# Another written order for all engines of a decoder kernel, with 24 instead of 19 products of constants on TensorE

## The chip, the cores and the metric

The kernel runs on the 8 cores of one Trainium2 chip. Each core computes one of 8 samples, and no core waits for another. The time is that of the slowest core, in device microseconds (us), one execution of the whole program. TensorE is called PE in the profile, VectorE DVE, ScalarE ACT, GpSimd POOL and the engine that issues most transfers SP.

## The reference

Two decoder layers on `x` of 256 tokens by 128 features per core, with a context `ctx` of the same size. After each of six blocks the result is added to `x` and normalized over the features:

```python
x = _layernorm(x + _L0_attn_ref(x, ...))        # 64 heads of 64; k and q relu; kv per token
x = _layernorm(x + _L0_xattn_ref(x, ctx, ctx, ...))  # 16 heads of 8, softmax over 256 keys
x = _layernorm(x + _L0_ffn_ref(x, ...))         # 8 experts of 256, top 2
x = _layernorm(x + _L1_attn_ref(x, ...))        # conv, gated delta rule over 256 tokens, 4 heads
x = _layernorm(x + _L1_xattn_ref(ctx, ctx, x, ...))  # elu features, prefix sums
x = _layernorm(x + _L1_ffn_ref(x, ...))         # 8 experts of 256 and a shared one, top 2
```

All of it is float32.

## The kernel before, in words

Every stage is written as Python generators, one per engine and strand of work. A generator issues a few instructions up to its next `yield`; such a piece is called a step here. The strands are F (the projections and the outer products of the first attention), X (the context's keys, values, prefix sums and small constants), W0 and W1 (the output projection, for tokens 0 to 127 and 128 to 255), C0 and C1 (cross attention and the first experts), D and Z (the convolution, gates, q, k and v of the delta rule; Z is the side that ends in the gate), S0 and S1 (the delta rule itself, in 6 levels of 64 by 64 products), T0 and T1 (its output, the fifth block and the last experts) and H. The digit is the half of the tokens. "C0.11" is the eleventh step of C0 on the engine in question.

`run` (line 1685) takes the strands of one engine and the text `ORDER[engine]` (lines 112 to 143) and issues the steps in just that order: `C0:2 W1:1` is two steps of C0, then one of W1. Each engine runs its own list in order and stops at the first instruction whose semaphore is not yet there, whatever stands behind it. SP's list is written out by hand (line 1698 on): the weights for k, for q and v, the context, the constants in pieces (`small_sb`), `wo_sb`, `x_in`, and the last two pieces of `small_sb`; then the two layers' expert weights, when their places are free.

H is on PE alone (`h_pe`, line 1452). A step of it is one product of 128x128 constants with 128x256 constants into a PSUM bank that nobody uses at that point. Nobody reads the result and nobody waits for it; it only keeps PE at work. `spare_bank` (line 1426) looks up which bank is free from how many steps of each strand are done, so it follows any order.

Float32 products appear in the profile as two records each (a group "x64" of the projections is 32 products, two steps of F).

Steps that the prediction speaks of, all in strand functions that the change leaves alone:
- F on PE (`f_pe`, line 446): 16 steps for k, then v0, the sum of k, q0, v1, q1, ... v7, q7, then ten steps "out" (five for each half of the tokens). v goes to banks 0 and 1 of `front` and is drained by ACT (two copies), q goes to banks 2 and 3 and is drained by DVE (line 184). The ten out steps are drained by DVE and by ACT and POOL in turn. The first out step waits until all of v and q is drained.
- X: on PE the keys (waits for `prep` and the context), the values, the prefix inputs, the product `wd`. On ACT the copy of the keys to `kpad` (the third X step on PE waits for it), an Exp, and `neg_a`, which waits for the last two pieces of `small_sb`. On DVE the prefix sums (lines 184, 178, 187, 196).
- W on PE: four steps of 64 records and a small fold that waits for ACT's copy `osum`. DVE's normalization of the half follows.
- C on PE: the transpose of the normalized half (C.1), q (C.2), eight steps of scores, which DVE reduces to maxima (line 190, four times 1.2 us per half), the transpose of the maxima (C.11), scores again, and so on up to the experts.
- S and T on PE: see `s_pe` (line 1224) and `t_pe` (line 1459).

Of the kernel before, what the change touches and what calls it, by code (L numbers as in the profile page):

```python
# [110 lines left out]

ORDER = {
    "pe": """
        F:21 H:1 F:2 H:1 F:2 X:1 F:2 H:1 X:1 F:1 H:1 F:1 X:1 F:6 X:1 F:1 H:1 F:3 H:1 F:1 W0:1 F:2 W0:1 F:1 W0:2 W1:1
        W0:1 W1:1 C0:2 W1:1 C0:3 W1:1 C0:2 W1:1 C0:3 C1:2 C0:1 C1:2 C0:1 C1:1 C0:3 C1:1 C0:3 C1:1 C0:1 C1:1 C0:1
        C1:1 C0:7 C1:1 C0:2 C1:1 C0:1 C1:5 C0:1 C1:3 C0:1 H:1 C1:4 C0:1 C1:3 C0:2 C1:1 C0:1 C1:2 C0:1 C1:2 C0:1 C1:1
        C0:2 C1:1 C0:1 C1:1 C0:1 C1:1 C0:2 C1:1 C0:1 C1:3 C0:1 C1:1 C0:2 C1:2 C0:1 C1:4 C0:2 C1:2 C0:1 C1:4 C0:1
        C1:1 D:2 H:1 S1:1 H:1 S0:2 S1:1 S0:1 S1:1 S0:1 H:1 S0:1 H:1 S1:2 S0:4 S1:1 S0:1 S1:1 S0:2 S1:2 S0:2 S1:2
        S0:1 S1:1 S0:3 S1:1 S0:2 S1:1 S0:2 S1:2 S0:1 S1:1 S0:1 S1:1 S0:1 S1:3 S0:1 S1:1 H:1 S0:1 S1:2 S0:1 H:1 S0:1
        S1:3 T0:2 S1:1 T0:1 S1:1 H:1 S1:1 T0:1 H:1 T0:1 H:1 T0:1 H:2 T1:3 T0:4 T1:2 T0:3 T1:1 T0:1 H:1 T0:2 T1:1  # L120
        T0:1 T1:3 T0:3 T1:2 T0:4 T1:2 T0:2 T1:2 T0:1 T1:2 T0:1 T1:2 T0:1 T1:1 T0:1 T1:1 T0:1 T1:2 T0:1 T1:2 T0:2
        T1:5 T0:3 T1:3 T0:1 T1:3 T0:1 T1:1 T0:1 T1:2
    """,
    "act": """
        F:4 X:1 F:3 X:1 F:3 X:1 F:2 W0:1 C0:1 W1:1 C1:1 C0:6 C1:2 C0:1 C1:2 C0:1 C1:2 C0:4 C1:1 C0:1 C1:1 C0:2 C1:4
        C0:1 C1:2 C0:1 C1:3 C0:1 C1:1 D:4 Z:1 D:3 Z:1 S1:1 S0:2 S1:1 Z:1 S0:3 S1:2 S0:1 Z:1 S0:1 S1:2 S0:3 S1:1 S0:1
        S1:1 S0:1 S1:4 T0:3 T1:1 T0:1 T1:1 T0:2 T1:1 T0:1 T1:1 T0:5 T1:1 T0:2 T1:2 T0:1 T1:1 T0:1 T1:1 T0:1 T1:1
        T0:1 T1:2 T0:1 T1:3 T0:2 T1:3 T0:2 T1:1 T0:1 T1:1 T0:1 T1:3 T0:2 T1:1 T0:1 T1:4
    """,
    "dve": """  # L130
        F:22 X:2 F:1 X:3 F:1 X:1 F:3 X:1 F:5 X:1 F:6 X:1 F:13 W0:5 C0:3 W1:5 C0:2 C1:1 C0:1 C1:5 C0:9 C1:2 C0:2 C1:2
        C0:2 C1:1 C0:1 C1:1 C0:1 C1:1 C0:1 C1:6 C0:2 C1:2 C0:2 C1:2 C0:1 C1:1 C0:2 C1:1 C0:1 C1:1 C0:1 C1:1 C0:1
        C1:4 C0:1 C1:1 C0:1 C1:2 C0:1 C1:1 D:19 S1:1 S0:2 S1:1 S0:4 S1:3 S0:1 S1:1 S0:1 S1:1 S0:1 S1:1 S0:3 S1:2
        S0:2 S1:2 S0:2 S1:1 S0:1 S1:1 S0:1 S1:1 S0:3 S1:1 T0:2 S1:2 T0:2 S1:2 T0:3 S1:1 T0:2 S1:1 T1:1 T0:1 T1:1
        T0:2 T1:1 T0:1 T1:1 T0:4 T1:4 T0:3 T1:1 T0:2 T1:1 T0:3 T1:1 T0:2 T1:2 T0:1 T1:3 T0:1 T1:1 T0:5 T1:1 T0:1
        T1:14 T0:1 T1:1 T0:2 T1:1 T0:4 T1:2 T0:1 T1:1 T0:1 T1:6 T0:3 T1:1 T0:2 T1:5 T0:3 T1:1 T0:1 T1:1 T0:1 T1:3
        T0:1 T1:1
    """,
    "pool": """
        F:1 X:1 F:5 W0:1 W1:1 C1:1 C0:2 C1:1 C0:1 C1:1 Z:6 S0:3 S1:1 Z:1 S1:1 S0:1 S1:2 S0:1 Z:1 S0:1 S1:1 Z:1 S0:1  # L140
        Z:1 S1:1 Z:1 T0:2 T1:1 T0:1 T1:2 T0:1 T1:1 T0:1 T1:1
    """,
}

# [1734 lines left out]
```

How the kernel before makes its waits and increments, by code:

```python
    def wait_ge(self, semaphore, value):  # L156
        if self.held is not None:
            self.raw.wait_ge(*self.held)
        self.held = semaphore, value
# [1 line left out]
    def holding(self, ins):  # L162
        if self.held is not None:
            ins._wait_ge(*self.held)
            self.held = None
        return ins
# [279 lines left out]
        def f_pe():  # L446
            for n, use in enumerate(uses):
                kind = use[0]
                double = fd[f_banks(use)[0] // 2]
                yield
                for b in f_banks(use):
                    k = last_of(n, b)
                    if k is not None and by_act(uses[k]):
                        pe.wait_ge(sem["front_act_drained"], act_drains[k + 1])
                    elif k is not None:
                        pe.wait_ge(sem["front_dve_drained"], dve_drains[k + 1])
                if kind == "k":
                    m = use[1]
                    if m == 0:
                        pe.wait_ge(sem["xT_loaded"], 16)
                    if m % (KU // K_CHUNKS) == 0:
                        pe.wait_ge(sem[f"wk_loaded{m // (KU // K_CHUNKS)}"], 16)
                    for k in range(2):
# [3 lines left out]
                    m = use[1]  # L467
                    if kind == "v":
                        pe.wait_ge(sem[f"qv_loaded{m % QV_SEMS}"], 16 * (m // QV_SEMS + 1))
                    w = "kqv".index(kind)
# [22 lines left out]
        def f_act():  # L493
# [3 lines left out]
                if kind == "v":  # L497
                    yield
                    act.wait_ge(sem["front_filled"], n + 1)
                    m = use[1]
```

## Time and profile before

| what | value |
|---|---|
| median of 2 runs | 250.32 us (250.28 to 250.36) |
| the profiled execution | 249.01 us |
| its span, slowest core (7) | 247.5 us, granted clock 0.920 |
| spans of all eight cores | 240.7 to 247.5 us |
| PE, DVE, ACT, POOL busy | 209.4, 126.1, 77.4, 42.7 us |
| HBM read | 19.48 MB |

The profiled execution took 1.5 us more than its slowest core's span, and 1.3 us less than the median. PE is busy for 85% of the span and no other engine for more than 51%. "Granted clock" is the share of TensorE's full speed (2.4 GHz) that it had; 0.5 is the lower of its two levels (1.2 GHz), and a value between is a mixture of both in time.

### The profile page before, as it was taken

To read this page: it belongs to the slowest core of one execution; us is meant where nothing else is said; L and a number is where in the kernel's file an instruction comes from. 1 tells how busy PE (TensorE), PEld (TensorE's weight loads), DVE (VectorE), ACT (ScalarE), POOL (GpSimd) and SP (SyncE) were. 2 spreads that over 40 slices of the span, in tenths; PEclk is the share of its full clock that TensorE was granted. 3 is DMA by queue.
4 is the path that set the end of the run, shared out by engine and by line. 5 is a ranking of instruction groups with operands and counts; after the bars stand their busy time and mean duration, and the time that the engine had idled before them with its cause. 6 is when DMAs were issued, how large, how long until landed. Compare 5 with 4: busy or idle time off the path is not lost.

```text
span 247.5 us, 7080 instructions; the slowest of 8 cores (240.7 to 247.5 us)
## 1 busy us (share of the span) xinstructions
PE 209.4 (85%) x3042; PEld 176.9 (71%) x3042; DVE 126.1 (51%) x365; ACT 77.4 (31%) x205; POOL 42.7 (17%) x57
## 2 busy tenths in 40 slices
...
GB/s 141 247 301 282 292 224 225 221 180 75 3 3 5 3 5 3 164 172 9 1 3 104 244 291 1 0 0 3 4 5 0 4 0 0 0 4 0 4 0 21
DMA packets 8655, 20.07 MB, mean 81 GB/s; under 512 B 688, under 2 KB 1584, under 8 KB 8112
## 3 DMA queue, kind: packets, MB, share of 16 engines
...
HBM read 19.48 MB, written 0.13 MB: 79 GB/s over the span
## 4 chain that ended last, share of the span: by engine, by line
PE 72%; DVE 13%; ACT 6%; issue 4%; POOL 2%; DMA 2%; POOLq 0%; DVEq 0%; ACTq 0%
PE front L169 42%; PE back L169 27%; DVE shared_sb L190 2%; ACT big_sb L175 2%; DVE big_sb L184 2%; PE back L172 2%; DMA x_inT<-in_xT 2%; DVE big_sb L178 1%; POOL mv L178 1%; DVE o_sb L178 1%; ACT L404 1%; PE front L172 1%; ACT wo_sb L175 1%; DVE res L184 1%; ACT shared_sb L175 1%
## 5 line engine op out<-in xcount | busy, mean ns | idle before, releaser
L169 PE MATMUL front<-x_inT,big_sb 128*64 128x128 f32 (+1 forms) x576 | 46.3, 291 | 7.8 <-DMA x_inT<-in_xT 5.1
L169 PEld LDWEIGHTS front<-x_inT,big_sb 128*64 128x64 f32 (+1 forms) x576 | 41.6, 146 | 12.7 <-DMA big_sb<-in_w_qkv 5.4
L178 POOL TENSOR_TENSOR mv<-mv,mhalf 128x1 f32<-128x1 f32 x12 | 6.5, 547 | 100.7 <-DVE mv L181 100.6
L169 PE MATMUL back<-big_sb 64*64 64x64 f32 (+4 forms) x306 | 21.2, 251 | 1.9 <-ACT big_sb L175 1.6
L169 PEld LDWEIGHTS back<-big_sb 64*64 64x64 f32 (+2 forms) x306 | 18.0, 158 | 3.9 <-ACT big_sb L175 1.9
L175 ACT ACTIVATE big_sb<-front 128x512 f32<-128x512 f32 (+1 forms) x10 | 5.6, 561 | 42.6 <-PE front L169 42.6
L184 DVE SCALAR_TENSOR_TENSOR big_sb<-front,ksum 128x1024 f32<-128x1024 f32 x8 | 9.8, 1219 | 15.1 <-PE front L169 15.1
L169 PE MATMUL back<-xT_pad,big_sb 128*128 128x128 f32 x112 | 16.9, 285 | 0.0
L169 PE MATMUL front<-wo_sb 64*64 64x64 f32 (+3 forms) x264 | 15.2, 239 | 1.4 <-DVE wo_sb L178 1.2
L169 PE MATMUL front<-xT_pad,big_sb 128*128 128x128 f32 x112 | 15.8, 276 | 0.0
L169 PEld LDWEIGHTS back<-xT_pad,big_sb 128*128 128x128 f32 x112 | 14.7, 197 | 0.6 <-issue 0.4
L169 PEld LDWEIGHTS front<-wo_sb 64*64 64x64 f32 (+2 forms) x264 | 13.1, 148 | 2.8 <-DVE wo_sb L178 1.5
L169 PE MATMUL back<-small_sb 128*128 128x256 f32 x32 | 14.4, 549 | 0.0
L169 PEld LDWEIGHTS front<-xT_pad,big_sb 128*128 128x128 f32 x112 | 14.0, 192 | 0.1
L175 ACT ACTIVATE wo_sb<-front,small_sb 128x128 f32<-128x128 f32 x36 | 11.3, 367 | 7.7 <-PE front L169 7.6
L184 DVE SCALAR_TENSOR_TENSOR stage_sb<-front,stage_sb 128x512 f32<-128x512 f32 x15 | 10.4, 692 | 4.0 <-PE front L169 4.0
L169 PE MATMUL front<-big_sb,wo_sb 128*128 128x128 f32 (+1 forms) x76 | 12.1, 284 | 0.1
L175 ACT ACTIVATE big_sb<-back 128x128 f32<-128x128 f32 (+4 forms) x16 | 4.9, 316 | 18.5 <-PE back L169 15.0
L169 PEld LDWEIGHTS front<-big_sb,wo_sb 128*128 128x128 f32 x76 | 10.0, 191 | 0.7 <-ACT wo_sb L175 0.3
L178 POOL TENSOR_TENSOR x_in<-x_in,small_sb 128x256 f32<-128x256 f32 x1 | 0.7, 729 | 55.5 <-DMA x_in<-in_x 55.5
L175 ACT ACTIVATE stage_sb<-front 128x924 f32<-128x924 f32 (+1 forms) x4 | 3.6, 888 | 19.5 <-PE front L169 19.5
L169 PE MATMUL front<-shared_sb,big_sb 64*64 64x66 f32 x256 | 6.4, 249 | 3.4 <-DVE o_sb L178 1.9
...
## 6 DMA issues: line engine op xcount, KB each, us to landing
...
probsT<-in_prep SPq DMA_DIRECT2D x1, 608.0 KB, 12.9
...
```

What stands on the lines that cost most here:

```text
L169: return self.holding(self.raw.matmul(*args, **kwargs))
L172: return self.holding(self.raw.transpose(*args))
L175: return self.holding(self.raw.activation(*args, **kwargs))
L178: return self.holding(self.raw.tensor_tensor(*args))
L184: return self.holding(self.raw.scalar_tensor_tensor(*args))
L190: return self.holding(self.raw.tensor_reduce(*args, **kwargs))
L404: act.raw.preload_act_table_set(names[0])
```

## The change

Only the four texts in `ORDER` change. No step, instruction, transfer, tile or semaphore is another; on DVE, ACT and POOL the same steps stand in another order, on PE too, and PE has 24 steps of H where it had 19. SP's list stays. One line of each of the PE texts:

```diff
-        F:21 H:1 F:2 H:1 F:2 X:1 F:2 H:1 X:1 F:1 H:1 F:1 X:1 F:6 X:1 F:1 H:1 F:3 H:1 F:1 W0:1 F:2 W0:1 F:1 W0:2 W1:1
+        F:23 X:1 F:3 X:1 F:3 X:1 F:4 X:1 F:5 H:1 F:2 W0:1 F:2 W0:2 F:1 W0:1 W1:2 W0:1 W1:2 C0:3 W1:1 C0:2 H:1 C0:3
```

and of ACT:

```diff
-        F:4 X:1 F:3 X:1 F:3 X:1 F:2 W0:1 C0:1 W1:1 C1:1 C0:6 C1:2 C0:1 C1:2 C0:1 C1:2 C0:4 C1:1 C0:1 C1:1 C0:2 C1:4
+        F:6 X:1 F:1 X:2 F:5 W0:1 C0:1 W1:1 C1:1 C0:4 C1:1 C0:1 C1:1 C0:1 C1:2 C0:1 C1:2 C0:3 C1:1 C0:1 C1:3 C0:2
```

Where the steps of H stand on PE: six in F before, one after; one in C before, eight after; two between D and S0.2 before, one after; two among the levels of S before (after S0.4 and S0.5), five after (behind S0.6, S1.5, S0.14, S0.18 and S0.24); two near the end of S in both; six before and seven after from there to the last experts. On DVE the first prefix sums change places: before, X.3, X.4 and X.5 (the sums) stood between the drains of q5 and q6 and X.6 between those of q6 and q7; now X.3 and X.4 stand between q5 and q6, X.5 between q6 and q7, and X.6 behind q7.

ACT, end of F's projections. `big_sb<-front` and `shared_sb<-front` are the two copies of one v, `kpad` the keys, `probsT<-probsT` the Exp, `stage_sb<-front` an out step. Before:

```order
L175 ACTIVATE big_sb<-front 128x64x8 [waits front_filled]
L175 ACTIVATE shared_sb<-front 128x64x8
L175 ACTIVATE probsT<-probsT 128x256 [waits x_dve]
L175 ACTIVATE big_sb<-front 128x64x8 [waits front_filled]
L175 ACTIVATE shared_sb<-front 128x64x8
L175 ACTIVATE stage_sb<-front 128x924 [waits front_filled]
L175 ACTIVATE stage_sb<-front 128x2x396 [waits front_filled]
L175 ACTIVATE neg_a<-small_sb 128x4 [waits small_loaded0,small_loaded1]
```

and now:

```order
L174 ACTIVATE kpad<-back,small_sb 128x256 [waits middle_loaded,x_psum]
L174 ACTIVATE kpad<-back,small_sb 128x256 x3
L174 ACTIVATE big_sb<-front 128x64x8 [waits front_filled]
L174 ACTIVATE shared_sb<-front 128x64x8
L174 ACTIVATE probsT<-probsT 128x256 [waits x_dve]
L174 ACTIVATE neg_a<-small_sb 128x4 [waits small_loaded0,small_loaded1]
L174 ACTIVATE big_sb<-front 128x64x8 [waits front_filled]
L174 ACTIVATE shared_sb<-front 128x64x8
L174 ACTIVATE stage_sb<-front 128x924 [waits front_filled]
```

`neg_a` with its wait for `small_sb` stood behind the last v and two out steps; it now stands ahead of the last v. The keys' copy, which stood behind v3, now stands behind v5.

PE, from the output projection to the cross attention's scores. `front<-wo_sb,big_sb` is W1, the products with `osum` are the folds of W0 (`back`) and W1 (`front`), L172 and L171 the transpose C.1, `xT_pad,small_sb` C.2, `kpad,qpad` the scores of C0. Before:

```order
L169 MATMUL back<-osum,small_sb 64x128 [waits osum_ready_0]
L169 MATMUL back<-osum,small_sb 64x128
L169 MATMUL front<-wo_sb,big_sb 64x128 x32
L172 MATMUL back<-small_sb,res 128x128 [waits x_dve,normed_0]
L169 MATMUL back<-xT_pad,small_sb 128x128 [waits xT_ready_0]
L169 MATMUL back<-xT_pad,small_sb 128x128 x3
L169 MATMUL front<-wo_sb,big_sb 64x128 x32
L169 MATMUL back<-kpad,qpad 128x256 [waits cross_dve_0]
L169 MATMUL back<-kpad,qpad 128x256 x5
L169 MATMUL front<-wo_sb,big_sb 64x128 x32
L169 MATMUL back<-kpad,qpad 128x256 x2
```

and now:

```order
L168 MATMUL back<-osum,small_sb 64x128 [waits osum_ready_0]
L168 MATMUL back<-osum,small_sb 64x128
L168 MATMUL front<-wo_sb,big_sb 64x128 x64
L171 MATMUL back<-small_sb,res 128x128 [waits x_dve,normed_0]
L168 MATMUL back<-xT_pad,small_sb 128x128 [waits xT_ready_0]
L168 MATMUL back<-xT_pad,small_sb 128x128 x3
L168 MATMUL back<-kpad,qpad 128x256 [waits cross_dve_0]
L168 MATMUL back<-kpad,qpad 128x256
L168 MATMUL front<-osum,small_sb 64x128 [waits osum_ready_1]
L168 MATMUL front<-osum,small_sb 64x128
L168 MATMUL back<-kpad,qpad 128x256 x4
L168 MATMUL front<-small_sb 128x256
```

All of W1 now stands ahead of C0's first step, and the fold of W1 in the midst of C0's first scores.

PE, from the end of S1 to the start of T1. `back<-wd_sb,big_sb` is T0.3, `front<-wo_sb 64x48` and `128x48` are S1.28 to S1.30, `back<-small_sb 128x256` is H. Before:

```order
L169 MATMUL front<-wo_sb 64x48 [waits u_ready_1]
L169 MATMUL front<-wo_sb 64x48 x3
L169 MATMUL back<-wd_sb,big_sb 128x128 [waits tail_act_0]
L169 MATMUL back<-wd_sb,big_sb 128x128
L169 MATMUL front<-wo_sb 64x48 [waits u_ready_1]
L169 MATMUL front<-wo_sb 64x48 x3
L169 MATMUL back<-small_sb 128x256
L169 MATMUL front<-wo_sb 128x48 [waits u_ready_1]
L169 MATMUL front<-wo_sb 128x48 x3
L172 MATMUL back<-small_sb,res 128x128 [waits normed_0]
```

and now:

```order
L168 MATMUL front<-wo_sb 64x48 [waits u_ready_1]
L168 MATMUL front<-wo_sb 64x48 x3
L168 MATMUL back<-small_sb 128x256
L168 MATMUL back<-wd_sb,big_sb 128x128 [waits tail_act_0]
L168 MATMUL back<-wd_sb,big_sb 128x128
L168 MATMUL front<-wo_sb 64x48 [waits u_ready_1]
L168 MATMUL front<-wo_sb 64x48 x3
L168 MATMUL back<-small_sb 128x256
L168 MATMUL front<-wo_sb 128x48 [waits u_ready_1]
L168 MATMUL front<-wo_sb 128x48 x3
L168 MATMUL back<-small_sb 128x256
L171 MATMUL back<-small_sb,res 128x128 [waits normed_0]
```

Two steps of H are new here, one ahead of T0.3 and one ahead of T0.4.

## Rows read from the trace of the kernel before

**Rows 1.** The cores view: span and mean granted clock.
```profile
core 4: 240.7 us, clock 0.943
core 5: 243.5 us, clock 0.917
...
core 7: 247.5 us, clock 0.920
```

**Rows 2.** The windows view, core 7: columns as in rows 8, the third last is the clock.
```profile
25.20:58.70 33.50, 31.59 (x473) 28.29 (x474) 11.96 (x15) 9.61 (x19) 0.73 (x1) 1.00 0.96 221
...
170.70:186.40 15.70, 15.59 (x438) 15.06 (x434) 7.10 (x21) 4.86 (x19) 9.19 (x12) 0.90 0.02 5
194.20:209.20 15.00, 13.97 (x55) 10.71 (x55) 6.16 (x23) 1.99 (x8) 2.10 (x3) 0.55 0.00 1
218.30:242.70 24.40, 23.63 (x204) 22.84 (x203) 17.40 (x68) 18.05 (x55) 0.00 (x0) 1.00 0.01 2
```

**Rows 3.** The chain that ended last: by engine, then from 25 us on (start, us, what).
```profile
PE 72%; DVE 13%; ACT 6%; issue 4%; POOL 2%; DMA 2%; POOLq 0%; DVEq 0%; ACTq 0%
...
25.24 5.46 PE front L169 x96
30.70 0.63 PE back L169 x2
```

**Rows 4.** The line of the `prep` transfer and that of the last piece of `small_sb`.
```profile
L1712 SPq DMA_DIRECT2D probsT<-in_prep x1: 782/782/782, 22.4 to 22.4; - x1
...
DMA to landing us min/median/max: 12.9/12.9/12.9
...
L1721 SPq DMA_DIRECT2D small_sb<-in_small x1: 429/429/429, 31.6 to 31.6; - x1
...
DMA to landing us min/median/max: 27.4/27.4/27.4
```

**Rows 5.** The timeline, 53 to 76 us: start, us, what, idle time before and its releaser.
```profile
57.37 0.60 ACT L175 ACTIVATE shared_sb<-front 128x512 f32<-128x512 f32 x1
...
58.69 1.97 PE L169 MATMUL front<-x_inT,big_sb 128*64 128x128 f32 x32 [1.87 <-DVE big_sb L184]
...
61.98 1.87 PE L169 MATMUL front<-big_sb 64*64 64x66 f32 x112 [1.31 <-DVE big_sb L184]
...
72.76 1.22 PE L169 MATMUL back<-small_sb 128*128 128x256 f32 x2
...
75.58 1.98 PE L169 MATMUL back<-wo_sb,o_sb 64*64 64x128 f32 x64
```

**Rows 6.** The timeline, 99 to 105 us, C0's maxima on DVE and the transpose C0.11.
```profile
102.53 2.35 DVE L190 TENSOR_REDUCE shared_sb<-back 128x4 f32<-128x1024 f32 x2
...
104.94 0.66 PE L172 MATMUL back<-small_sb,shared_sb 128*128 128x128 f32 x4 [0.41 <-DVE shared_sb L190]
```

**Rows 7.** The timeline on PE, 194 to 203 us.
```profile
195.23 1.09 PE L169 MATMUL front<-wo_sb 64*64 64x48 f32 x8
196.24 1.52 PE L169 MATMUL back<-wd_sb,big_sb 128*128 128x128 f32 x4
...
201.53 1.06 PE L169 MATMUL back<-small_sb 128*128 128x256 f32 x2
```

**Rows 8.** The windows view of cores 4 and 5, 202 to 210 us.
```profile
core 4: us, PE busy (x) PEld busy (x) DVE busy (x) ACT busy (x) POOL busy (x), PEclk, DMA share, GB/s
...
202.00:210.00 8.00, 6.07 (x43) 4.97 (x43) 6.31 (x32) 4.94 (x14) 1.46 (x3) 1.00 0.00 0
...
core 5: us, PE busy (x) PEld busy (x) DVE busy (x) ACT busy (x) POOL busy (x), PEclk, DMA share, GB/s
...
202.00:210.00 8.00, 6.96 (x30) 6.04 (x30) 3.99 (x21) 2.34 (x10) 0.54 (x1) 0.50 0.00 0
```

**Rows 9.** The timeline on PE, 170 to 174 and 184 us, weight loads of S at either clock.
```profile
170.63 2.96 PEld L169 LDWEIGHTS back<-big_sb 64*64 64x64 f32 x48
...
184.30 1.42 PEld L169 LDWEIGHTS front<-wo_sb 64*64 64x64 f32 x40
```

More of the change, by code:

```diff
@@ new lines @@
+        H:1 C0:1 H:1 C1:1 C0:1 C1:1 C0:1 H:1 C1:1 C0:2 C1:2 C0:5 C1:2 C0:1 C1:2 C0:8 C1:1 C0:1 C1:1 C0:1 C1:2 H:1
+        C1:5 H:1 C1:1 C0:1 C1:4 C0:1 C1:3 C0:1 C1:1 H:1 C1:2 C0:1 C1:1 C0:2 C1:1 C0:1 C1:1 C0:3 H:1 C1:4 C0:1 C1:1
+        C0:1 C1:1 C0:1 C1:1 C0:1 C1:2 C0:1 C1:5 C0:7 C1:5 C0:1 C1:2 C0:1 D:2 S0:1 H:1 S0:2 S1:2 S0:2 S1:1 S0:1 H:1
+        S0:3 S1:2 H:1 S0:2 S1:2 S0:1 S1:2 S0:1 S1:1 S0:1 H:1 S1:1 S0:1 S1:1 S0:1 S1:1 S0:1 S1:2 S0:1 H:1 S0:4 S1:2
+        S0:2 H:1 S0:1 S1:2 S0:1 S1:2 S0:1 S1:1 H:1 S0:1 H:1 S1:2 S0:1 S1:3 H:1 T0:2 S1:1 H:1 T0:1 S1:1 H:1 S1:1 H:1
@@ L123 @@
+        T0:2 H:1 T0:1 T1:1 H:1 T1:1 H:1 T1:1 T0:4 T1:1 T0:1 T1:1 T0:3 T1:1 T0:4 T1:1 T0:3 T1:3 T0:2 T1:3 T0:4 T1:1
+        T0:3 T1:6 T0:1 T1:3 T0:1 T1:3 T0:2 T1:5 T0:3 T1:3 T0:1 T1:3 T0:2 T1:3
     """,
     "act": """
-        F:4 X:1 F:3 X:1 F:3 X:1 F:2 W0:1 C0:1 W1:1 C1:1 C0:6 C1:2 C0:1 C1:2 C0:1 C1:2 C0:4 C1:1 C0:1 C1:1 C0:2 C1:4
-        C0:1 C1:2 C0:1 C1:3 C0:1 C1:1 D:4 Z:1 D:3 Z:1 S1:1 S0:2 S1:1 Z:1 S0:3 S1:2 S0:1 Z:1 S0:1 S1:2 S0:3 S1:1 S0:1
-        S1:1 S0:1 S1:4 T0:3 T1:1 T0:1 T1:1 T0:2 T1:1 T0:1 T1:1 T0:5 T1:1 T0:2 T1:2 T0:1 T1:1 T0:1 T1:1 T0:1 T1:1
@@ L128 @@
-        T0:1 T1:2 T0:1 T1:3 T0:2 T1:3 T0:2 T1:1 T0:1 T1:1 T0:1 T1:3 T0:2 T1:1 T0:1 T1:4
+        F:6 X:1 F:1 X:2 F:5 W0:1 C0:1 W1:1 C1:1 C0:4 C1:1 C0:1 C1:1 C0:1 C1:2 C0:1 C1:2 C0:3 C1:1 C0:1 C1:3 C0:2
+        C1:3 C0:1 C1:1 C0:2 C1:2 C0:1 C1:1 C0:1 C1:1 D:6 Z:1 D:1 Z:1 S0:2 S1:1 Z:1 S1:1 S0:4 S1:2 S0:1 S1:2 S0:1
+        S1:1 S0:1 Z:1 S0:1 S1:1 S0:2 S1:4 T0:2 T1:1 T0:2 T1:1 T0:3 T1:1 T0:1 T1:1 T0:6 T1:1 T0:3 T1:3 T0:1 T1:1 T0:1
+        T1:2 T0:1 T1:1 T0:1 T1:3 T0:1 T1:4 T0:2 T1:2 T0:1 T1:2 T0:2 T1:1 T0:1 T1:4
@@ L129 @@
     """,
     "dve": """
[L131 to L135, printed above, removed]
```

21 lines of the change are left out of this document (9 added, 12 removed).

## The prediction

> **What bounds the kernel now.** I read the views in this order. The chain that ended last [rows 3] is for 72% of the span work of PE, with DVE at 13% and ACT at 6% and little that waits for transfers: PE's list is what has to get shorter or fuller. The windows by stage [rows 2] say where. From 25 to 59 us PE is at work for 31.6 of 33.5 us at full clock, in the levels of the delta rule (170.7 to 186.4) for 15.6 of 15.7, in the last experts for 23.6 of 24.4. An instruction more there costs its full length. From 194 to 209 PE looks as busy (14.0 of 15.0), but at a granted clock of 0.55, near the lower of the two levels (1.2 GHz): much of this busy time is slow work, not much work. The timeline then gives the waits: PE stands 1.9 and 1.3 us for DVE before q7 and before the first out step [rows 5], and for DVE's maxima before C0.11 [rows 6]. Last, the eight cores run one program and need 240.7 to 247.5 us [rows 1], and the clock is where they part, as shown below. Only the slowest counts.
>
> **The change part by part.** I follow by how much the new order is ahead of the old one at five places.
>
> *F up to W0.* Six H become one. Each costs 0.63 us at full clock [rows 3], and four of them stood among the projections, where PE never waits: 2.5 us less. Three things take from this. The first X step moves up to behind q2. PE gets there at 25.24 + 5.46 = 30.7, and after v2 and q2 (a piece of F takes 5.46 / 3 = 1.82) at 34.3; `prep` lands at 22.4 + 12.9 = 35.3 [rows 4], so PE waits 1.0. The copy of the keys on ACT now stands behind v5, and by the same counting the third X step waits for it for some 0.9 (an estimate). And ACT's `neg_a` now stands ahead of v7: it waits for the last piece of `small_sb`, which lands at 31.6 + 27.4 = 59.0 [rows 4], and the copies of v7 end only some 1.1 later (two of 0.60 that overlap, the row at 57.37 in [rows 5]), with `neg_a` itself about 60.3. What is queued behind it on ACT is v7 and all out steps, and PE's first out step waits for v7. DVE in turn is quicker: the prefix sums no longer stand before q6, so the waits of 1.9 and 1.3 [rows 5] would end earlier, with q7 drained at about 59.3. The later of the two decides: the first out step at 60.4 instead of 61.98, 1.6 ahead. In the out steps the H of 1.22 us ahead of the sixth one goes ([rows 5], the row at 72.76; the clock was down), and DVE's copy of `wd` moves behind a drain that PE waits for, some 0.4 (an estimate): W0.1 starts at 72.4 instead of 75.58 [rows 5], 3.2 ahead. Bounds: 0 (if what stands behind ACT's new wait lets the out steps slip) to 4.5.
>
> *W and the first scores.* C0.1 now stands behind all four pieces of W1, two more than before, at 1.98 each as W0's [rows 5]: 4.0 later, so C0's first half starts 0.8 behind the old order. But no W1 stands between C0's scores any more, and DVE gets them at once. Its four maxima are 4.9 us of work (two are 2.35 [rows 6]); the first starts as late as before, the second 1.2 earlier, the normalization of the second half still stands between the second and the third. I get C0.11 at 103.9 instead of 104.94 [rows 6]: 1.0 ahead. Of the 3.2 the greater part is lost here, since PE has no other work to give the gaps. Bounds: 3 ahead (if the second half, whose W1 ends 6 us earlier, leads from here on) to 1 behind.
>
> *C, D and up to the first levels of S.* Eight H now stand in C where one did, at full clock 4.4 us more of PE. I cost them at nothing: each stands at a step that waits for DVE, ACT or POOL (the waits before C0.11 in [rows 6] are of that kind), and that waiting hides them. If the cover is gone, they cost 0.6 each. Their number and the unknown gaps are worth 2 us either way; I take 0, still 1.0 ahead.
>
> *The levels of S.* The two H behind S0.4 and S0.5 go. They ran at the lower clock, 1.06 to 1.22 each as in [rows 7] and [rows 5], 2.4 us together, on the way to S0.6. But four H (behind S1.5, S0.14, S0.18 and S0.24) come into a stretch in which PE has no gap [rows 2]: 4 x 0.63 = 2.5. Besides, DVE and POOL now serve the first half before the second, which helps S0 and delays S1 by about a microsecond, and S1 ends last. Net 0, between 2.5 less and 2.5 more; still 1.0 ahead.
>
> *From S to the last experts.* Two more H stand on the way of T0, ahead of T0.3 and ahead of T0.4: 1.06 us each at the lower clock (the H at 201.53 in [rows 7]), 0.6 at full. Against that stands the clock. Cores 4 and 5 have nearly the same busy times until 202; then one has 1.00 and the other 0.50 [rows 8], and they end at 240.7 and 243.5 [rows 1]. So 8 us at the lower level cost 2.8 us here. On core 7 the products of eight records between 195 and 199 take 1.09, and T0.3 1.52 [rows 7]; the clock came back after the last two of the old H, which stood side by side. The new order has six H between S1.27 and T0.7, the first ahead of T0.1, where the old one had five from 198.7 on. I take it that the clock returns one such stretch earlier on the slowest core: 2.8 less, 1.2 more for the two H, 1.6 less. Bounds: 2.1 more (the clock as before) to 4.4 less (two stretches at full clock).
>
> The Trainium skill says in "TensorE: Matmul & The Clock Gate", Part 4, that transposes do not count as activity for the clock. By that rule the H and not T's transposes must bring it back; it would leave the term where it is.
>
> *The last experts.* The H ahead of T0.15 goes: 0.4 of its 0.63. The rest of that stage has the same products and the same number of table loads on ACT, in other turns.
>
> The sum: -1.0 + 0 + 0 - 1.6 - 0.4 = -3.0 us. The profiled execution took 249.01, so 246.0; it was 1.3 below the median of the runs, 250.32, which gives 247.3.
>
> The same page, Part 1, has a rule against this change: when three or more cores of a die run dense products, the clock falls to 13/16, so every product added would slow its neighbours. The rows do not bear it out: 1.00 with PE at work for 94% of 33.5 us, and 1.00 in the last experts with 97% [rows 2], with eight cores at work. By the rule the levels of S alone, 15.1 us of weight loads, would need 3.5 us more; by the rows nothing.
>
> **The rivals.**
>
> *More than 2% faster (26%).* The clock stays up over both stretches of 8 us: 4.4 less instead of 1.6, and the front keeps 2 or 3 us of its lead, since the second half of the tokens has its W1 done early and fills the gaps of the first: 250.3 - 3 - 4.4 - 0.4 = 242.5 to 244.5. For it speaks that core 4 had the clock back at 202 even with the old order [rows 8]; against it that PE has nothing to do for 1 to 2 us before T0.1 and one H of 0.63 fills little of it.
>
> *No gain (20%).* The lead of the front is eaten up by C0.1's later place and by the second half in S, and the two H ahead of T0.3 and T0.4 run at the lower clock: -1.0 + 1.0 + 2.1 - 0.4 = +1.7, so 249 to 252.
>
> *The change doesn't do what it says (in the last case).* The added H don't move the clock at all, because it falls in the gap before them and rises by the other work. That is the same time, 1 us around 250.3.
>
> *More than 2% slower (9%).* One mechanism: the levels of S start at the lower clock and stay there. The new order has no H ahead of S0.6, and the old two ran just before the clock came back. Weight loads take 2.96 us / 48 = 62 ns at the lower level and 1.42 / 40 = 36 at the full one [rows 9]; for all 438 records [rows 2] that is 11.4 us, and 250.3 - 3 + 11.4 = 258.7. It makes the kernel 2% slower from some 310 records (8 us) at the lower level on.
>
> **How the numbers follow.** 45% for the forecast, with its own range of 245.5 to 249.0; 26, 20 and 9% for the others. The low end, 242.8, is the fast rival's; the high end, 252.5, holds the whole of "no gain" and the start of the slow one. A measurement can tell about 2% (5 us) from no change. Under 245.3 lies the fast rival, over 255.3 only the slow one: 0.26, 0.66 and 0.08.
>
> **What would show it.** In the profile after: no record of H between 25 and 60 us; ACT idle before `neg_a` for a transfer until about 59, and PE's first out step at 60 to 61; W0.1 at 72 to 73; C0.11 at 103 to 105; eight H from C on with no change of PE's busy time beyond their own length; the window from W1's end to the last experts at a clock above 0.7 instead of 0.55. The forecast is wrong if the first out step comes before 59 or after 62, if the levels of S run below 0.8 of the clock or take over 17 us, or if the clock after S is again near 0.5 on the slowest core.

## The result, and the profile after

The new order is slower: 261.51 us median of the kernel after, 1.038 times the kernel before, with a 95% interval of 1.030 to 1.046. The forecast was 247.3 us, with a range of 242.8 to 252.5. Its executions scatter more than those of before in the same comparison (257.5 to 277.4 us beside 246.9 to 250.5, median 248.37), and the profiled one, 257.75 us, is near their lower end. Nearly all kernels here, the one before too, have executions in which the cores of one die show a lower clock and take some per cent longer; medians and lists below hold them, ratios and their intervals leave them out, and where fewer than two others were left there is no ratio.

The cores view of the kernel after: no core is spared. Before, the same three took 244.0, 240.7 and 247.5.

```profile
core 2: 247.3 us, clock 0.953
...
core 4: 254.4 us, clock 0.916
...
core 7: 256.2 us, clock 0.904
```

The chain that ended last, by engine. It answers to [rows 3]: PE has 63% of it instead of 72, and transfers have 11% instead of 2. The second line is the chain by line, and names the transfer of `prep`, `probsT<-in_prep`, 6%.

```profile
PE 63%; DVE 11%; DMA 11%; ACT 7%; issue 4%; SPq 3%; POOL 1%; POOLq 0%; DVEq 0%; ACTq 0%
PE front L168 33%; PE back L168 27%; DMA probsT<-in_prep 6%; DMA big_sb<-in_w_qkv 5%; DVE shared_sb L189 2%; ACT big_sb L174 2%; ACT L403 2%; PE back L171 2%; SPq L1708 1%; DVE big_sb L183 1%; SPq L1702 1%; DVE o_sb L177 1%; PE front L171 1%; POOL mv L177 1%; DVE big_sb L177 1%
```

The timeline of PE after, core 7, answering to [rows 5]. The columns are start, us, what, and in brackets the idle time ahead and its releaser.

```profile
25.11 8.95 PE L168 MATMUL front<-x_inT,big_sb 128*64 128x128 f32 x160 [0.77 <-DVE ksum L180]
37.77 3.75 PE L168 MATMUL back<-probsT 128*128 128x256 f32 x8 [3.72 <-DMA probsT<-in_prep]
41.46 6.31 PE L168 MATMUL front<-x_inT,big_sb 128*64 128x128 f32 x96
...
65.37 1.87 PE L168 MATMUL front<-big_sb 64*64 64x66 f32 x112 [0.54 <-DVE big_sb L183]
68.88 1.64 PE L168 MATMUL front<-big_sb 64*64 64x66 f32 x96 [1.64 <-DVE o_sb L177]
...
79.37 3.69 PE L168 MATMUL back<-wo_sb,o_sb 64*64 64x128 f32 x64
...
99.90 0.33 PE L171 MATMUL back<-small_sb,res 128*128 128x128 f32 x1
...
113.64 1.06 PE L171 MATMUL back<-small_sb,shared_sb 128*128 128x128 f32 x4
```

PE is done with q2 at 34.06 and then stands still for 3.72 us. The eight records of the keys then take 3.75 us; in the old order, without a wait, they took 1.99 in the row below. The next 96 records take 6.31 instead of the 5.46 of [rows 3]. The first out step starts at 65.37 instead of 61.98, W0.1 at 79.37 instead of 75.58, C0.1 at 99.90 instead of 92.04 and C0.11 at 113.64 instead of 104.94. From there the distance hardly changes: 8.7 us at C0.11, 8.8 at PE's last product (251.8 instead of 243.0).

The timeline of PE before, core 7: the keys in their old place.

```profile
39.18 1.99 PE L169 MATMUL back<-probsT 128*128 128x256 f32 x8
```

The transfer itself, from the view of the tile: after, core 7, and before, core 5. The answering row of before's core 7 is in [rows 4] (12.9).

```profile
L1711 SPq DMA_DIRECT2D probsT<-in_prep x1: 1808/1808/1808, 22.9 to 22.9; - x1
...
DMA to landing us min/median/max: 8.8/11.8/14.7
```

```profile
L1712 SPq DMA_DIRECT2D probsT<-in_prep x1: 2073/2073/2073, 22.5 to 22.5; - x1
...
DMA to landing us min/median/max: 9.2/12.3/15.4
```

The longest of the three numbers is `prep` (the shortest is the context). It lands at 22.9 + 14.7 = 37.6 after. On the eight cores of before it took 12.4 to 15.4; on core 5 it landed at 37.9, and PE came to the keys at 38.47. The old order had 0.6 us to spare there, with two H and the steps v3 and q3 as cover.

The windows view after, core 7: us, busy time of PE, PEld, DVE, ACT and POOL, then the clock, the share of the DMA engines and GB/s. The row at 178.50 answers to the one at 170.70 in [rows 2] and the row at 202.39 to the one at 194.20. The last row holds the whole stage behind it, of which [rows 2] has only the part from 218.3 us on.

```profile
37.77:65.37 27.60, 25.55 (x340) 22.48 (x341) 8.85 (x13) 7.36 (x16) 0.72 (x1) 0.90 0.66 162
65.37:79.37 14.00, 9.09 (x371) 7.92 (x371) 8.92 (x22) 1.77 (x2) 4.96 (x2) 0.81 0.01 2
79.37:99.90 20.53, 19.96 (x661) 18.91 (x661) 4.81 (x15) 2.16 (x3) 7.85 (x8) 0.88 0.02 5
99.90:113.64 13.74, 11.96 (x65) 7.01 (x61) 6.77 (x10) 0.83 (x3) 1.43 (x3) 0.80 0.59 153
178.50:194.10 15.60, 15.60 (x403) 13.70 (x401) 7.68 (x21) 4.30 (x17) 11.54 (x16) 1.00 0.01 4
202.39:218.18 15.79, 14.39 (x58) 10.82 (x58) 6.00 (x23) 2.09 (x8) 2.10 (x3) 0.57 0.00 0
218.18:251.80 33.62, 30.97 (x255) 29.14 (x255) 23.84 (x103) 23.96 (x72) 1.86 (x4) 1.00 0.01 1
```

Before, PE had the full clock from 25 to 59 us [rows 2]; now it is 0.90 over the stretch behind the wait, and stays below 1 up to C0.11. Of the prediction's own signs of being wrong two came: the first out step at 65.37, later than 62, and a clock of 0.57 behind S on the slowest core, where it had forecast more than 0.7. The third did not: the levels of S took 15.6 us at 1.00.

Since the clock scatters from core to core, one core shows too little. The table has the median over the eight cores of each profiled execution, from PE's timeline of every core: "to out" from its first product for k to the first out step, "out" from there to W0.1, "W" to C0.1, "C" to C0.11, "C to D" to D's first product with 259 columns, "to S" to the first 64x64 product of S, "S" to T0.1, "T" to T0.12, "end" to PE's last product. In brackets stands the range where it is wide. "To S" holds D. The parts are medians each, so their sum need not be the median of the whole.

| kernel | to out | out | W | C | C to D | to S | S | T | end |
|---|---|---|---|---|---|---|---|---|---|
| before | 56.4 | 13.0 | 16.0 | 13.1 | 44.5 | 16.0 | 25.8 (25.1-27.7) | 14.3 (12.6-15.0) | 34.7 |
| after | 58.9 | 13.5 | 20.4 | 13.0 (11.6-14.0) | 45.6 | 15.5 | 27.5 | 14.2 (11.2-16.7) | 33.6 |
| after_keys_back | 55.4 (53.2-58.9) | 13.9 | 20.2 | 13.0 | 46.1 | 15.5 | 27.9 | 16.1 | 33.6 |
| prep_earlier | 53.6 | 13.6 | 20.1 | 12.3 | 45.6 | 15.5 | 28.1 | 16.5 | 33.6 |
| w1_back | 55.0 (54.4-60.0) | 13.7 | 16.2 | 13.8 | 45.3 | 15.5 | 27.8 | 16.1 | 33.6 |
| after_c_without_h | 56.7 (54.0-60.9) | 13.6 | 19.9 | 11.9 | 45.2 | 15.5 | 27.5 | 13.5 | 33.6 |
| front_after_rest_before | 59.8 (54.7-64.8) | 13.4 | 20.2 | 13.5 | 46.2 | 16.5 | 26.4 | 13.6 | 33.8 |
| before_keys_early | 57.9 (55.3-64.4) | 12.5 | 15.9 | 12.9 | 44.9 | 16.2 | 27.1 | 14.3 | 33.8 |
| rest_after_less_h | 56.9 | 12.8 | 15.8 | 13.0 | 44.5 | 15.5 | 25.6 | 12.7 (11.2-17.0) | 33.6 |
| t_without_h | 56.7 | 13.1 | 16.5 | 13.0 | 44.7 | 15.5 | 25.5 | 13.8 (13.0-14.6) | 35.3 |

After against before this is +2.5 to the first out step, +4.4 in W, +1.1 in C to D, +1.7 in S and -1.1 at the end; the whole, from the first product for k to the last product, is 242.5 instead of 234.3 us in the median, 8.2 more.

One execution is a small sample of the wait. Four of these kernels share all that is issued up to W0.1: after, w1_back, after_c_without_h and front_after_rest_before. Their "to out" is 58.9, 55.0, 56.7 and 59.8. Core by core they agree. On 11 of their 32 cores PE waits less than 1.7 us for `prep`, the keys take 1.96 to 1.99 us, and the first out step starts at 58.8 to 60.8. On the other 21 PE waits 2.1 to 6.7 us, the keys take 3.0 to 3.8 on all but one, and the first out step starts at 61.7 to 69.9.

### The profile page after: what moved, and what is told of

Read it like the earlier page. It is cut to its first block, busy times and chain, and to the rows that moved or that the text cites. A ratio compares the mean times of both kernels' runs of the same rounds, so it can differ in the third digit from the quotient of the medians.

```text
span 256.2 us, 7100 instructions; the slowest of 8 cores (247.3 to 256.2 us)
## 1 busy us (share of the span) xinstructions
PE 215.8 (84%) x3052; PEld 181.4 (71%) x3052; DVE 124.5 (49%) x365; ACT 76.0 (30%) x205; POOL 41.7 (16%) x57
## 4 chain that ended last, share of the span: by engine, by line
PE 63%; DVE 11%; DMA 11%; ACT 7%; issue 4%; SPq 3%; POOL 1%; POOLq 0%; DVEq 0%; ACTq 0%
PE front L168 33%; PE back L168 27%; DMA probsT<-in_prep 6%; DMA big_sb<-in_w_qkv 5%; DVE shared_sb L189 2%; ACT big_sb L174 2%; ACT L403 2%; PE back L171 2%; SPq L1708 1%; DVE big_sb L183 1%; SPq L1702 1%; DVE o_sb L177 1%; PE front L171 1%; POOL mv L177 1%; DVE big_sb L177 1%
## 5 line engine op out<-in xcount | busy, mean ns | idle before, releaser
L168 PE MATMUL front<-x_inT,big_sb 128*64 128x128 f32 (+1 forms) x576 | 46.2, 293 | 7.9 <-DMA x_inT<-in_xT 5.6
L168 PEld LDWEIGHTS front<-x_inT,big_sb 128*64 128x64 f32 (+1 forms) x576 | 42.1, 148 | 12.3 <-DMA big_sb<-in_w_qkv 5.9
L168 PE MATMUL back<-big_sb 64*64 64x64 f32 (+4 forms) x306 | 20.2, 238 | 2.4 <-ACT big_sb L174 2.4
L168 PEld LDWEIGHTS back<-big_sb 64*64 64x64 f32 (+2 forms) x306 | 16.7, 144 | 5.5 <-issue 2.2
L168 PE MATMUL back<-xT_pad,big_sb 128*128 128x128 f32 x112 | 16.2, 277 | 0.0
L168 PE MATMUL front<-wo_sb 64*64 64x64 f32 (+3 forms) x264 | 14.3, 235 | 1.2 <-DVE wo_sb L177 1.2
L168 PEld LDWEIGHTS back<-xT_pad,big_sb 128*128 128x128 f32 x112 | 14.3, 193 | 0.2 <-ACT shared_sb L174 0.2
L168 PEld LDWEIGHTS front<-wo_sb 64*64 64x64 f32 (+2 forms) x264 | 12.3, 144 | 2.8 <-DVE wo_sb L177 1.5
L168 PEld LDWEIGHTS front<-xT_pad,big_sb 128*128 128x128 f32 x112 | 13.9, 192 | 0.0
L168 PE MATMUL back<-small_sb 128*128 128x256 f32 x32 | 13.7, 518 | 0.0
L168 PE MATMUL front<-big_sb,wo_sb 128*128 128x128 f32 (+1 forms) x76 | 11.9, 283 | 0.1
L168 PE MATMUL back<-wo_sb,o_sb 64*64 64x128 f32 x256 | 9.7, 308 | 0.1
L168 PE MATMUL back<-probsT 128*128 128x256 f32 (+2 forms) x20 | 6.4, 464 | 3.7 <-DMA probsT<-in_prep 3.7
## 6 DMA issues: line engine op xcount, KB each, us to landing
probsT<-in_prep SPq DMA_DIRECT2D x1, 608.0 KB, 14.7
small_sb<-in_small SPq DMA_DIRECT2D x1, 548.0 KB, 11.6
```

What stands on the lines that cost most here:

```text
L168: return self.holding(self.raw.matmul(*args, **kwargs))
```

## The experiments

**The keys, three ways.** In *after_keys_back* PE's first X step stands behind q3 again.

```diff
-        F:23 X:1 F:3 X:1 F:3 X:1
+        F:25 X:1 F:1 X:1 F:3 X:1
```

> The kernel after with one edit on PE: the first X step (the keys, which wait for `prep`) stands behind q3 again, as in the kernel before, all else as after. Theory A (the moved step makes the loss: PE waits 3.7 us for `prep`, the clock falls behind that wait, and the second half of the loss, in the output projection, hangs on it too): W0.1 at 75 to 77 instead of 79.4 on the slowest core, the median within 2 us of the kernel before, 247 to 251. Theory B (only the wait and the slow products behind it hang on the step, 3.4 us; the slow clock in the output projection comes from the H that were taken out of the outer products): W0.1 at 75 to 76, but its 64 records still take 3.7 us instead of 2.0, C0.1 4 us behind before, median 253 to 257. Theory C (other engines' orders make the loss): no gain over after, about 260.

Measured: 254.0 to 267.1 us in four executions (no ratio), beside 250.32 of before. "To out" falls from 58.9 to 55.4, which by itself shows little, as w1_back has 55.0 with the front of after. W stays at 20.2 and C at 13.0, so theory A is out as the whole. So is B's cause: W has the clock at 1.00 on seven of the eight cores (the windows of each core) and still takes 20.2. The loss there is in the order.

*before_keys_early* is the reverse: the kernel before with the keys behind q2, the H behind them.

> The kernel before with one edit on PE: the first X step stands behind q2, as after; the H that stood between q2 and v3 now stands behind it. Theory A: PE waits 2 to 4 us for `prep`, the clock falls to its lower level behind the wait, first out step at 65 instead of 62, and the median rises by 6 us or more, 255 or above. Theory B: the wait and the slow products cost 3 to 4 us, the rest keeps its clock thanks to the H in the outer products: 251 to 253. Theory C: within 1 us of before.

Measured: 254.55 us, 1.020 times before (1.008 to 1.033), between the two theories. PE's timeline of cores 2 and 7 shows why one number doesn't do: on the first it waits 2.09 us and goes on at full clock, on the second 4.26, and what follows is slow, the H too.

```profile
37.57 1.97 PE L168 MATMUL back<-probsT 128*128 128x256 f32 x8 [2.09 <-DMA probsT<-in_prep]
39.37 0.59 PE L168 MATMUL back<-small_sb 128*128 128x256 f32 x2
```

```profile
38.99 3.75 PE L168 MATMUL back<-probsT 128*128 128x256 f32 x8 [4.26 <-DMA probsT<-in_prep]
42.53 1.06 PE L168 MATMUL back<-small_sb 128*128 128x256 f32 x2
```

On six cores the first out step comes at 61.2 to 63.8, on cores 5 and 7 at 70.2 and 67.6. The slowest core of that execution, with 252.5 us, is core 5; core 7 took 247.6.

*prep_earlier* takes the wait away and leaves all four orders of after as they are.

```diff
                 for k in range(W_CHUNKS):
+                    if k == 4:
+                        sp.dma_start(prep_sb[:, 0:NPREP], prep[:, :]).then_inc(sem["prep_loaded"], 16)
                     if k >= QV_SEMS:
...
-                sp.dma_start(prep_sb[:, 0:NPREP], prep[:, :]).then_inc(sem["prep_loaded"], 16)
```

> The kernel after with its orders untouched; only SP issues the `prep` transfer ahead of the fifth piece of q and v instead of behind all eight. It takes away the wait of the early keys without moving them. Theory A: PE waits under 0.3 us at the keys, no core shows a clock below 1.00 between there and the first out step, which then starts at 59 to 61 instead of 62.7 to 65.5, unless the later pieces of q and v now come too late; median 4 us under after. Rival (the fall of the clock at the keys has another cause than the wait): the clock falls there all the same, first out step at 61 or later.

Measured: 255.21 us, 1.024 times before (1.002 to 1.046); no core waits, none is below the full clock up to the first out step, which starts at 58.0 to 60.8. PE's timeline of core 7:

```profile
33.51 1.99 PE L168 MATMUL back<-probsT 128*128 128x256 f32 x8
35.44 5.73 PE L168 MATMUL front<-x_inT,big_sb 128*64 128x128 f32 x96
...
58.30 1.86 PE L168 MATMUL front<-big_sb 64*64 64x66 f32 x110 [0.79 <-DVE big_sb L183]
```

It is 7 us earlier than after's 65.37, and "to out" is 5.3 us less in the median. So the wait and the clock behind it are the loss up to the first out step. The kernel is still slower than before, so they are not all of it. ACT's `neg_a` ahead of v7, the prediction's limit, is none in after: on all eight cores PE's first out step waits 0.54 us for DVE there. It shows only once the front is quick, on core 0 of prep_earlier, whose ACT rows follow (v7 behind `neg_a`); its first out step starts at 60.76, the latest of the eight.

```profile
59.21 0.21 ACT L174 ACTIVATE neg_a<-small_sb 128x4 f32<-128x4 f32 x1 [5.67 <-DMA small_sb<-in_small]
59.32 0.59 ACT L174 ACTIVATE big_sb<-front 128x512 f32<-128x512 f32 x1
```

**W1.** *w1_back* leaves the keys early and weaves W1 into C0 as before (DVE's W1.1 behind C0.3 goes with it, and the H that stood behind C0.5 stands behind C0.8).

```diff
-        W0:1 W1:2 W0:1 W1:2 C0:3 W1:1 C0:2 H:1 C0:3 H:1
+        W0:1 W1:1 W0:1 W1:1 C0:2 W1:1 C0:3 W1:1 C0:2 W1:1 C0:1 H:2
```

> The kernel after, with W1 woven into C0's first steps as in the kernel before (two pieces of W1 ahead of C0's first step instead of four, the others and the fold between its scores; DVE's W1.1 behind C0.3 again). The keys stay early. Theory A (three places in the front, each for itself): from W0.1 to C0's transpose of the maxima (C0.11) 29 to 30 us instead of the 33.4 of after; the front up to W0.1 as in after; median 3 to 4 us under after. Rival B (the time there goes with the clock, which low activity in the front has brought down, not with the order): 32 to 34 us as after.

Measured: 258.18 us, 1.028 times before (1.012 to 1.044). From W0.1 to C0.11 30.0 us in the median instead of after's 33.3 (29.3 to 30.5 on all cores), and C has the full clock on all eight. So mainly theory A. Rival B has a share: on after's cores 2 and 6, which had the full clock in W and in C, the stretch took 31.7 and 31.4, so of the 3.3 some 1.5 are the order and the rest the clock (an estimate from two cores). The clock can hang on the order too; no run parts the two. *w1_and_keys_back* has both edits.

> The kernel after with both edits: W1 as in w1_back and the keys behind q3 as in after_keys_back. Theory A: the front up to C0.11 as fast as before's or up to 2 us faster (four H fewer in F): C0.11 at 102 to 105 on the median core; what is left over before is the rest's, as in front_before_rest_after: median 248 to 251. Rival B: C0.11 at 107 or later.

Measured: 250.1 and 252.1 us, and twice 264; C0.11 at 100.5 to 105.8, 104.2 in the median (before: 101.9 to 105.2). So up to C0.11 the two edits together bring the time of before back. The whole is not back: the three lowest times of before in that comparison are 245.3 to 248.0. The keys' own part of it can't be told from these medians, as w1_back alone has C0.11 at 104.1; its latest core has it at 109.0, with both edits at 105.8.

**Front and rest.** *front_before_rest_after* joins all four orders of before ahead of the first D or Z step with those of after from there on; *front_after_rest_before* is the reverse.

> All four orders of the kernel before up to the end of the cross attention and first experts (everything ahead of the first D or Z step), those of after from there on. All theories that put the loss into the front (A and B) expect 247 to 250, that is no worse than before. If the second half costs something too (the five H among the levels of S, seven in T): 250 to 253. If it gains what the prediction said of it (2.0 us less): 245 to 247.

> The reverse: orders of after up to the end of the first experts, those of before from there on. Theories A and B: as slow as after, 257 to 263, with the same spread over the runs. If the second half of after has a part in the loss, or if its H keep the clock: 3 us or more away from after.

Measured: 0.998 times before (0.989 to 1.007), and 260.5 to 267.1 us, as slow as after. The change is lost in its front; the rest is neither gain nor loss that can be told.

**The four H of the projections.** *before_four_h_less* is the kernel before with `F:25 X:1 F:2 X:1 F:2 X:1` where four H stood between these steps.

> The kernel before without the four H that stand among the projections ahead of the third X step; nothing else. By the prediction's term they cost 0.63 each where PE never waits: first out step 2.5 us earlier, 59.3 instead of 61.8. Theory A (they cover the wait for `prep`: without the two ahead of the keys PE reaches them 1.3 us earlier and waits on the cores where `prep` lands after 37 to 38, and for DVE before q7 by more): first out step 0 to 1.5 us earlier on most cores, later by 2 or more on one or two of the eight, with a clock below 1.00 there; the median within 2 us of before.

Measured: 0.996 times before (0.991 to 1.001). "To out" is 55.3 instead of 56.4 (1.1 us, not 2.5); two cores wait 0.6 and 0.4 for `prep`, with no fall of the clock.

**The H of the rest.** *rest_after_less_h* is front_before_rest_after without the five H among the levels of S.

> front_before_rest_after without the five H among the levels of S (behind S0.6, S1.5, S0.14, S0.18 and S0.24). Theory A (S has no gap, each H there costs its 0.6): from the first product of S to T0.1 24.5 to 25.5 us instead of 27.7, and the median 2 us under front_before_rest_after, if T keeps its clock. Rival (those H keep the clock up for S and T): S at a clock under 0.95 or T0.1 to T0.12 at the lower clock on all cores, 16 us or more, and no gain.

Measured: 1.003 times before (0.985 to 1.021). S takes 25.6 us on all cores at the full clock, 2.1 less than with them. *t_without_h* also drops the seven from S1.27 to T0.7.

> rest_after_less_h without the seven H between S1.27 and T0.7. Theory A (they bring the clock back in T): T0.1 to T0.12 at a clock of 0.5 to 0.6 on all eight cores and 14 us or more, where rest_after_less_h had 11.2 to 12.7 at 0.86 to 1.00 on five cores. Rival (the clock there comes from where the cores stand in their turns, not from H): the same mixture of 11 and 16 us, less the length of the H.

Measured: 246.97 us. The rival for the clock is out: all eight cores run T at 0.50 to 0.59. But T takes 13.0 to 14.6 us, where with the H it takes 11.2 to 17.0 (rest_after_less_h). Three windows show it, on after's core 2 and core 4 (T with H, clock back, and not back), and on core 7 of t_without_h:

```profile
202.00:214.00 12.00, 9.18 (x57) 6.88 (x56) 8.13 (x38) 3.96 (x15) 2.64 (x4) 1.00 0.00 0
```

```profile
198.90:214.80 15.90, 14.87 (x56) 11.37 (x55) 5.71 (x21) 1.81 (x7) 2.10 (x3) 0.50 0.00 0
```

```profile
197.00:211.00 14.00, 10.87 (x45) 8.57 (x44) 7.43 (x34) 3.48 (x14) 2.10 (x3) 0.55 0.00 0
```

With the H PE is at work for 14.87 of 15.90 us on core 4, much of it H at 1.06 to 1.22. An H is a stake. T and the end together, core by core, are 48.3 to 50.0 us without the seven H (median 48.8); in rest_after_less_h, which differs by them alone, they are 44.7 to 51.7 (median 47.0). Most cores win and the worst one loses, and the time of the kernel is that of its slowest core. In the profiled executions the spans of the eight cores lie within 2.0 us of each other without the H (243.4 to 245.4) and 11.9 us apart with them (235.6 to 247.5).

*t_without_h_timed* is the same kernel, timed.

> The kernel of t_without_h again, timed. If the H in T only pay on cores where the clock returns, and cost double on the others: the median 0.5 to 1.5% under the kernel before (246 to 248 beside some 249), the spans of the eight cores of a run within 3 us of each other. If they pay on the whole: 1% or more above before.

Measured: 0.996 times before (0.992 to 1.000): at best half a per cent. The cores are not within 3 us of each other: in its thirteen executions they lie 3.2 to 8.3 us apart, so the 2.0 of the single one was luck. And since rest_after_less_h, with the H, has 1.003 (0.985 to 1.021), the timed runs do not show whether the seven H gain or lose. *after_c_without_h* is the kernel after without its eight H in C.

> The kernel after without its eight H in C. The prediction costed them at nothing. If that holds: from C0's transpose (C0.1) to D 58 to 60 us, within 1 us of after's 58.6 (13.0 + 45.6). If they stand in PE's way: 2 to 4 us less. If they keep the clock up: a lower clock there and 1 us more or above.

Measured: 257.8 and 265.0 us. C takes 11.9 on every core, though the clock is 0.72 to 0.85; with the H it was 11.6 at full clock and 12.9 to 14.0 where it fell. From C0.1 to D the cores fall into two groups in both kernels: without the H 57.0 to 57.1 on five cores and 59.1 to 59.2 on three, with them 56.8 to 56.9 on three and 59.4 to 59.6 on five. The 58.6 of the expectation is a sum of two medians; the median of the distance itself is 59.4. Group against group the eight H cost 0.4 us at most, so the forecast of nothing holds. Whether they have a part in how many cores fall into the slower group, one execution of each does not show.

**Three attempts at a better kernel.** *reciprocal_later* is prep_earlier with the reciprocal of the prefix sums moved behind the out drains.

```diff
-        F:22 X:2 F:1 X:2 F:1 X:1 F:1 X:1 F:5 X:1 F:3 X:1 F:2 X:1 F:16
+        F:22 X:2 F:1 X:2 F:1 X:1 F:17 X:1 F:2 X:3 F:8
```

> prep_earlier with one edit on DVE: the reciprocal step of the prefix sums (X.6, 1.75 + 0.36 us) and what follows it in X move from between q7's drain and the first out drain into the gaps further behind (X.6 behind the out drain F.41, X.7 to X.9 behind F.43). Theory (the out steps take 13.6 us instead of the 11.4 that they take at full clock in the old order, because the reciprocal delays the first out drain that PE waits 1.6 us for): from the first out step to W0.1 11.4 to 12.2 us at full clock, W0.1 at 70 to 71.5 on the median core. Rival (the out steps are slow for the clock, or for POOL's and ACT's turns): 13 us or more as in prep_earlier, and only the wait of PE for `o_sb` moves to a later out step.

Measured: 260.75 us. Its edit made a new wait, and the size in question isn't measured by it. The timeline of core 4, all engines:

```profile
76.25 2.60 POOL L176 TENSOR_TENSOR big_sb<-stage_sb,rnorm 128x896 f32<-128x896 f32 x1 [5.05 <-DVE rnorm L194]
76.36 0.47 DVE L191 COPY wd_sb<-back 128x128 f32<-128x128 f32 x2
76.76 2.12 DVE L179 TENSOR_SCALAR neg_a<-neg_a 128x4 f32<-128x4 f32 x1
78.93 0.73 PEld L167 LDWEIGHTS back<-wo_sb,o_sb 64*64 64x64 f32 x16 [4.83 <-DVE neg_a L179]
```

W0.1 waits for the last X step on DVE, `neg_a`, which had been early enough in every order until I moved it. *all_mended* carries the same mistake.

> A version put together from what the runs showed: keys behind q2 and no H among the projections as after, `prep` issued ahead of the fifth piece of q and v, the reciprocal in the later gaps as in reciprocal_later, the out steps, W and C of the kernel before, the rest as in rest_after_less_h. If the parts add up: first out step at 58.5 to 59.5, W0.1 at 70 to 71.5, C0.11 at 99 to 100.5, the rest 132 to 138 on a core, the slowest core's span 239 to 242 and the median 240 to 244, 2 to 3% under before. If the slower parts come back (the clock of T falls on one core in eight in every run): 244 to 247, within 2% of before.

Measured: 253.24 us, 1.019 times before (1.013 to 1.025). First out step at 57.8 to 60.8, out 18.6 us instead of 13. Two versions with DVE's front as before did better, *front_less_h_rest_mended* and *fewest_h* (which has six H in all, not the eight that its text says):

> before_four_h_less and rest_after_less_h in one, with `prep` issued ahead of the fifth piece of q and v: DVE, ACT and POOL orders of the kernel before up to the first experts, the four H ahead of the third X step left out, then the rest as in rest_after_less_h. If the parts add up: first out step at 59 to 60.5 on every core with no clock below 1.00 ahead of it, C0.11 at 101 to 102.5, the rest 133 to 138 by core, median 1 to 2% under before (243.5 to 246). If not: within 1% of before, because the slowest of eight cores still draws the low clock in T.

> t_without_h and before_four_h_less in one: the front of the kernel before without the four H ahead of the third X step, the rest as t_without_h; `prep` where it was. Eight H in all are left. If the parts add up, another 1.5 us under t_without_h_timed: 245 to 247, 1 to 2% under before.

Measured: 0.994 (0.990 to 0.999) and 0.995 times before (0.992 to 0.999). These are the lowest ratios here: half a per cent less time than before, with 13 and 6 H instead of 19, and intervals that end just below 1. The parts do not add up to the 1 or 2% of the sum.

## Why the prediction was wrong, point by point

On core 7 the forecast was 3.0 us less and the profile has 8.8 more at PE's last product, 11.8 apart. Of these 5.0 arise up to the first out step (65.4 instead of 60.4), 2.0 from there to W0.1, 2.8 from there to C0.11, and 2.1 behind it.

*The early keys.* This is the step that failed: "`prep` lands at 22.4 + 12.9 = 35.3, so PE waits 1.0". The landing time was that of one core in one execution. On the eight cores of before `prep` landed at 34.6 to 38.1, so behind an arrival of PE at 34.3 the wait to be priced was 0.3 to 3.8, and the slowest core takes the end of it. In after it was 2.1 to 4.6 on the eight, 3.7 on core 7. And nothing was priced for the clock: the keys took 3.0 to 3.8 us on all eight instead of 2.0. The bound of 0 to 4.5 ahead at W0.1 did not hold either, W0.1 came 3.8 later than before. The rest of this term was near: without the wait the first out step is at 58.0 to 60.8 in prep_earlier, and at 58.8 to 60.8 on the 11 cores with a wait of less than 1.7 us, where the forecast had 60.4. Its reason for 60.4, ACT as the last to come, held for one core of prep_earlier and for none of after.

*The H among the projections.* The prediction has "four of them stood among the projections, where PE never waits: 2.5 us less". Mis-sized: 1.1 us in before_four_h_less. They also covered the landing of `prep`, so the two halves of the term belong together.

*The out steps.* Forecast 12.0 us from the first out step to W0.1 (72.4 - 60.4), measured 14.0 on core 7 and 13.5 in the median. The order does not explain this. PE now waits 1.64 us for DVE's first drain (the row at 68.88), ahead of which DVE does a reciprocal that stood ahead of q7's drain before, and then 0.93 and 1.27 for the next drains; the old order has waits of 0.33, 0.34 and 1.92 instead. But with all the waits of the new order the stretch takes 11.0 us on core 4 of w1_back and 10.9 on core 5 of front_after_rest_before, both at a clock of 1.00, no more than the 11.4 of the old order at 1.00 (cores 2 to 4 of front_before_rest_after). What comes on top is the clock, 0.78 to 0.88 on seven cores of after, and gaps in which PE waits for nothing that the profile shows ("issue"): 0.5 to 3.0 us of them on the cores of after. Core 3 of prep_earlier has 13.6 us at a clock of 1.00, with 2.2 us of such gaps. What makes them stays open. The expectation of reciprocal_later, and its edit, rest on the 13.6 and on the reciprocal as its cause, which these cores do not bear out.

PE's timeline of the fifth out step and W0.1, core 4 of w1_back and core 3 of prep_earlier:

```profile
68.76 1.87 PE L167 MATMUL front<-shared_sb,big_sb 64*64 64x66 f32 x112 [1.29 <-DVE o_sb L176]
70.79 1.98 PE L167 MATMUL back<-wo_sb,o_sb 64*64 64x128 f32 x64 [0.15 <-issue]
```

```profile
67.55 1.76 PE L168 MATMUL front<-shared_sb,big_sb 64*64 64x66 f32 x105 [1.27 <-DVE o_sb L177]
71.33 0.34 PE L168 MATMUL front<-shared_sb,big_sb 64*64 64x66 f32 x7 [2.02 <-issue]
71.89 2.60 PE L168 MATMUL back<-wo_sb,o_sb 64*64 64x128 f32 x64 [0.21 <-issue]
```

*W1 ahead of C0.* Mechanism right, up to the clock. From W0.1 to C0.11 forecast 31.5 us; measured 31.4 and 31.7 on the two cores of after with the full clock all along, 33.3 in the median and 34.3 on core 7, where the clock is 0.88 in W and 0.80 in C.

*Eight H in C at nothing.* This held: 56.8 to 56.9 us from C0.1 to D with them and 57.0 to 57.1 without, on the cores of the faster group. That five cores of after took 59.4 to 59.6, core 7 among them, was not forecast.

*The levels of S.* Forecast net 0, and on core 7, from whose rows it was worked out, S takes 27.5 instead of 27.7. In the median it is +1.7, because the other cores of before needed only 25.1 to 27.6: their clock in S was 0.87 to 1.00, where core 7 had 0.88. All eight have 27.5 to 28.4 now. The five H among the levels cost 2.1 together (rest_after_less_h), 0.42 each; the prediction had counted four of them, at 2.5.

*From S to the last experts.* Forecast 1.6 less, because the clock would return earlier on the slowest core. It did not: core 7 lost 0.8 in T, at a clock of 0.57, and won 0.2 behind it, 0.6 more on the whole, inside the bound of 2.1 more. T and the end together, core by core, are 44.7 to 50.3 us instead of 47.2 to 50.7, in the median 48.6 instead of 48.2. The argument from cores 4 and 5 [rows 8] was right in that a returned clock is worth much (T takes 11.2 at 1.00 and 15.8 to 16.7 at 0.53 to 0.57), and wrong in that the added H would bring it back on the core that counts.

*The H ahead of T0.15.* Forecast 0.4 less; not tried by itself. The whole stretch that holds it is 0.2 shorter on core 7.

*The rivals.* The slow one that the prediction named didn't happen: the levels of S ran at a clock of 1.00. The kernel is slower by other mechanisms, first the wait that the forecast had priced at 1.0 us, with the clock behind it.
